# Scale and shift columns as matmuls on TensorE, and a new order of the first loads

## The diff under test

Four columns (two of scale, two of shift) are made by TensorE, as `wmod` block times the column of silu(c), straight into PSUM; `wmod` for sa and ca is stored untransposed for that. VectorE's products and sums for them go. The scale columns run between the first and the second group of fillers, the shift columns behind the first projection. `w_kv` leaves from ScalarE's queue in the place of x's first half, which leaves from SyncE's, ahead of the second half. The second group of fillers has 4, not 6.

```diff
-FIRST_FILL, SECOND_FILL = 8, 6
+FIRST_FILL, SECOND_FILL = 8, 4
 LOADS = [
-    ("x", 0, 1), ("wqkv", 0), ("wqkv", 1), ("SA",), ("x", 1), ("mask",), ("x", 2), ("angles", 0), ("x", 3),
+    ("x", 0, 0), ("x", 0, 1), ("wq",), ("SA",), ("x", 1), ("mask",), ("x", 2), ("angles", 0), ("x", 3),
 PE_ORDER = [
-    ("XT", 0, 0), ("wmean", 0), ("XT", 0, 1), ("wmean", 1), ("proj", 0, 0), ("wbias",), ("proj", 0, 1),
+    ("XT", 0, 0), ("wmean", 0), ("XT", 0, 1), ("wmean", 1), ("proj", 0, 0), ("sa",), ("proj", 0, 1), ("wbias",),
 DVE_ORDER = [
-    ("stats", 0), ("wc", 0), ("SA",), ("wc", 1), ("scales", 0), ("stats", 1), ("silu",), ("scales", 1),
+    ("stats", 0), ("wc", 0), ("wc", 1), ("SA",), ("scales", 0), ("stats", 1), ("silu",), ("scales", 1),
...
+                def columns(to, weights_, loaded):
+                    pe.wait_ge(loaded, 16)
+                    for j in range(KD):
+                        for k in range(KD):
+                            last = nc.tensor.matmul(to[:, j:j + 1], weights_[:, k, j * P:(j + 1) * P], s_cols[:, k:k + 1],
+                                                    start=(k == 0), stop=(k == KD - 1))
+                    return last
...
                 fill(FIRST_FILL)
+                pe.wait_ge(dve_silu, 1)
+                columns(ca_ps, wmodA_raw[:, MOD_A[CA] * KD:(MOD_A[CA] + 1) * KD, :], l_ca).then_inc(pe_ca, 1)
                 pe.wait_ge(dve_idle, 2)
...
+                    elif kind == "sa":
+                        columns(sa_ps, wmodA_raw[:, MOD_A[SA] * KD:(MOD_A[SA] + 1) * KD, :], l_sa).then_inc(pe_sa, 1)
...
-                act.dma_start(x_tok[:, 0, 0:2], io["x"][0][:, 0:2]).then_inc(l_x0[0], 16)
+                act.dma_start(w_kv[:], io["wkvT"]).then_inc(l_wkv, 16)
...
                 def shift_columns():
-                    dve.wait_ge(l_sa, 16)
-                    sa = modA_cols[:, MOD_A[SA], :]
-                    columns_of(SA, sa, wmodA_raw, MOD_A[SA], s_row_ps, products)
-                    nc.vector.tensor_copy(sa_rows[:], sa.unsqueeze(2).broadcast_to([P, KD, P])).then_inc(dve_sa, 1)
+                    dve.wait_ge(pe_sa, 1)
+                    nc.vector.tensor_copy(sa_rows[:], sa_ps.unsqueeze(2).broadcast_to([P, KD, P])).then_inc(dve_sa, 1)
...
-                dve.wait_ge(pe_srow, 1)
-                dve.wait_ge(l_ca, 16)
-                ca = modA_cols[:, MOD_A[CA], :]
-                columns_of(CA, ca, wmodA_raw, MOD_A[CA], s_row_ps, products)
-                nc.vector.tensor_scalar(ca_rows[:], ca.unsqueeze(2).broadcast_to([P, KD, P]), 1.0, 1.0 / D,
+                dve.wait_ge(pe_ca, 1)
+                nc.vector.tensor_scalar(ca_rows[:], ca_ps.unsqueeze(2).broadcast_to([P, KD, P]), 1.0, 1.0 / D,
...
-        "wmodA": np.stack([by_partition(mod[part].T) for part in ("sa", "ca")]),
+        "wmodA": np.stack([by_partition(mod[part]) for part in ("sa", "ca")]),
```

More of the change, by code:

```diff
@@ L207, in block_on_core @@
         s_row_ps = banks[3][:, 0:D]
+        ca_ps, sa_ps = banks[6][:, D:D + KD], banks[3][:, D:D + KD]
         y_banks = [(banks[5], banks[6]), (banks[3], banks[7])]
@@ L276, in block_on_core @@
         brow = keep("brow", [P, QKV])
-        products = [brow[:, k * D:(k + 1) * D] for k in range(KD)]
         c_cols, c_exp, c_sig, c_rec, s_cols = (keep(n, [P, KD]) for n in ("c_cols", "c_exp", "c_sig", "c_rec", "s_cols"))
-        mod_cols, modA_cols = keep("mod_cols", [P, 6, KD]), keep("modA_cols", [P, len(MOD_A), KD])
+        mod_cols = keep("mod_cols", [P, 6, KD])
         gb_size, s_row = keep("gb_size", [P, KD]), keep("s_row", [P, D])
@@ L302, in block_on_core @@
         s_gT, s_out, l_g = sem("s_gT"), sem("s_out"), [sem(f"l_g{e}") for e in range(E)]
+        dve_silu, pe_ca, pe_sa = sem("dve_silu"), sem("pe_ca"), sem("pe_sa")
         pe_srow, l_wga, pe_wmean, pe_wbias = sem("pe_srow"), sem("l_wga"), sem("pe_wmean"), sem("pe_wbias")
@@ L391, in _ @@
                         load_modulation(SA, l_sa)
-                    elif kind == "wqkv":
-                        to, source, loaded = ((w_kv, io["wkvT"], l_wkv), (w_q, io["wqT"], l_wq))[where[0]]
-                        sp.dma_start(to[:], source).then_inc(loaded, 16)
+                    elif kind == "wq":
+                        sp.dma_start(w_q[:], io["wqT"]).then_inc(l_wq, 16)
                     elif kind == "x":
@@ L1108, in _ @@
                 step(nc.vector.reciprocal(c_rec[:], c_sig[:]))
-                step(nc.vector.tensor_tensor(s_cols[:], c_cols[:], c_rec[:], ALU.mult))
+                nc.vector.tensor_tensor(s_cols[:], c_cols[:], c_rec[:], ALU.mult).then_inc(dve_silu, 1)
+                dve.wait_ge(dve_silu, 1)
                 dve.wait_ge(pool_ident, 2)
@@ L1112, in _ @@
                     nc.vector.tensor_scalar(s_diag[:, k, :], ident_sb[:], s_cols[:, k:k + 1], None, ALU.mult).then_inc(dve_diag, 1)
-                dve.wait_ge(pe_srow, 1)
-                dve.wait_ge(l_ca, 16)
-                ca = modA_cols[:, MOD_A[CA], :]
-                columns_of(CA, ca, wmodA_raw, MOD_A[CA], s_row_ps, products)
-                nc.vector.tensor_scalar(ca_rows[:], ca.unsqueeze(2).broadcast_to([P, KD, P]), 1.0, 1.0 / D,
+                dve.wait_ge(pe_ca, 1)
+                nc.vector.tensor_scalar(ca_rows[:], ca_ps.unsqueeze(2).broadcast_to([P, KD, P]), 1.0, 1.0 / D,
                                         ALU.add, ALU.mult).then_inc(dve_modA, 1)
-                nc.vector.tensor_scalar_add(mod_cols[:, CA, :], ca, 1.0)
-                nc.vector.tensor_scalar(mod_cols[:, CAQ, :], ca, 1.0, SCALE, ALU.add, ALU.mult)
-                nc.vector.tensor_scalar(caq_rows[:], ca.unsqueeze(2).broadcast_to([P, KD, P]), 1.0, SCALE / D,
+                nc.vector.tensor_scalar_add(mod_cols[:, CA, :], ca_ps, 1.0)
+                nc.vector.tensor_scalar(mod_cols[:, CAQ, :], ca_ps, 1.0, SCALE, ALU.add, ALU.mult)
+                nc.vector.tensor_scalar(caq_rows[:], ca_ps.unsqueeze(2).broadcast_to([P, KD, P]), 1.0, SCALE / D,
                                         ALU.add, ALU.mult).then_inc(dve_caq, 1)
@@ L1138, in _ @@
                     elif kind == "srow":
+                        dve.wait_ge(pe_srow, 1)
                         nc.vector.tensor_copy(s_row[:], s_row_ps).then_inc(dve_srow, 1)
```

## What the kernel has to compute

```python
mod = silu(c) @ wmod                      # sa, ca, ga, sb, cb, gb: 256 each
h = layernorm(x) * (1 + ca) + sa
x = x + clamp(ga) * attention(h)          # causal, 2 query heads, 1 key head, rope
h = layernorm(x) * (1 + cb) + sb
x = x + clamp(gb) * experts(h)            # 8 dense experts 256 -> 1024 -> 256, gelu, gated
```

## Baseline

| | |
|---|---|
| time, median of 3 runs | 268.59 us (268.32 to 306.9) |
| profiled execution: time | 268.2 us |
| profiled execution: span of the slowest core | 266.5 us (cores 265.4 to 266.5) |
| granted TensorE clock, core 0 | 1.000 |
| busy TensorE matmul (PE) | 260.7 us, 98% |
| busy VectorE (DVE) | 188.5 us, 71% |
| busy ScalarE (ACT) | 137.0 us, 51% |
| busy GpSimd (POOL) | 137.2 us, 51% |
| chain that ended last | PE 94%, DMA 3%, DVE 1% |

### Profiler output for the unedited kernel

The page is one execution under the profiler, slowest core; times in us unless marked ns, Lnnn a source line. Parts: engine busy times, 40 slices in busy tenths (PEclk is TensorE's granted clock), DMA queues, the critical chain, the costliest instruction groups (busy, mean ns, idle before and its releaser), DMA issues.

```text
span 266.5 us, 3906 instructions; the slowest of 8 cores (265.4 to 266.5 us)
## 1 busy us (share of the span) xinstructions
PE 260.7 (98%) x1344; PEld 219.6 (82%) x1347; DVE 188.5 (71%) x415; ACT 137.0 (51%) x261; POOL 137.2 (51%) x109
## 2 busy tenths in 40 slices
PE   8899999999999999999999999999999999999994
PEld 8777667788899999988888888888888888888884
DVE  2898988988479846987588468647838746845745
ACT  2264557387786476745353544445353544444350
POOL 1027947543038004475368738756665854873800
PEclk9999999999999999999999999999999999999999
DMA  5993000042022300422853584223142233222002
GB/s 123 315 326 112 0 0 1 2 159 85 2 77 81 82 0 4 156 82 71 211 194 124 106 163 164 81 79 113 52 153 79 79 109 130 81 79 79 0 2 79
DMA packets 9427, 25.52 MB, mean 96 GB/s; under 512 B 1696, under 2 KB 1984, under 8 KB 9408
## 3 DMA queue, kind: packets, MB, share of 16 engines
q1 hardware_dynamic: 9120, 24.75, 30.5%
q10 hardware_dynamic: 288, 0.52, 0.5%
HBM read 24.72 MB, written 0.54 MB: 95 GB/s over the span
## 4 chain that ended last, share of the span: by engine, by line
PE 94%; DMA 3%; DVE 1%; issue 1%; SPq 0%; DVEq 0%
PE bank L464 11%; PE bank L465 11%; PE bank L466 11%; PE bank L492 11%; PE bank L494 11%; PE bank L493 11%; PE bank L573 7%; PE bank L638 7%; PE bank L623 3%; DMA w_kv<-wkvT_dram 3%; PE bank L605 2%; PE bank L442 2%; PE bank L607 2%; PE bank L606 2%; PE bank L557 1%
## 5 line engine op out<-in xcount | busy, mean ns | idle before, releaser
L1076 DVE TENSOR_TENSOR h_lo<-g_sb,h_hi 128x512 fp32r<-128x512 f32 (+1 forms) x72 | 69.9, 979 | 52.1 <-ACT h_hi L791 51.7
L788 ACT ACTIVATE g_sb<-bank,b_cols 128x512 f32<-128x512 f32 (+1 forms) x72 | 46.3, 643 | 84.5 <-PE bank L466 83.8
L1261 POOL TENSOR_TENSOR w_lo<-w_raw,w_hi 128x512 fp32r<-128x512 f32 x32 | 42.3, 1321 | 87.7 <-DVE w_hi L1086 87.7
L492 PE MATMUL bank<-h_hi,w_hi 128*128 128x512 f32 (+1 forms) x152 | 54.3, 357 | 0.0
L493 PE MATMUL bank<-h_hi,w_lo 128*128 128x512 f32 (+1 forms) x152 | 54.0, 355 | 0.0
L494 PE MATMUL bank<-h_lo,w_hi 128*128 128x512 f32 (+1 forms) x152 | 54.0, 355 | 0.0
L464 PE MATMUL bank<-h_hi,w_hi 128*128 128x512 f32 (+1 forms) x144 | 53.6, 372 | 0.0
L465 PE MATMUL bank<-h_lo,w_hi 128*128 128x512 f32 (+1 forms) x144 | 52.7, 366 | 0.0
L466 PE MATMUL bank<-h_hi,w_lo 128*128 128x512 f32 (+1 forms) x144 | 52.6, 365 | 0.0
L1262 POOL TENSOR_TENSOR w_lo<-w_raw,w_hi 128x512 fp32r<-128x512 f32 x32 | 47.7, 1491 | 0.0
L791 ACT ACTIVATE h_hi<-bank,b_cols 128x512 fp32r<-128x512 f32 (+1 forms) x72 | 45.9, 637 | 0.0
(11 more groups left out here) (180 smaller groups left out, 334.1 us busy)
## 6 DMA issues: line engine op xcount, KB each, us to landing
w_raw<-w_dram SPq DMA_DIRECT2D x32, 512.0 KB, 3.3
g_rows<-gates_scratch SPq DMA_DIRECT2D x8, 256.0 KB, 6.2
x_tok<-x_dram SPq DMA_DIRECT2D x3, 512.0 KB, 10.3
angles<-angles_dram SPq DMA_DIRECT2D x4, 256.0 KB, 13.3
wmodB_raw<-wmodB_dram SPq DMA_DIRECT2D x1, 768.0 KB, 13.0
wmodA_raw<-wmodA_dram ACTq DMA_DIRECT2D x1, 256.0 KB, 3.3
x_tok<-x_dram ACTq DMA_DIRECT2D x1, 256.0 KB, 6.0
x_tok<-x_dram SPq DMA_DIRECT2D x1, 256.0 KB, 5.8
```

Of the source, the lines that this page charges most:

```text
L492: nc.tensor.matmul(y, hi, h_hi[:, ring, tokens], start=(f == 0), stop=False)
L788: nc.scalar.activation(g_sb[:, u % G_RING, tokens], source, ACT.Gelu_apprx_tanh, bias=bias).then_inc(act_g, 1)
L1076: nc.vector.tensor_tensor(h_lo[:, u % H_RING, tokens], g_sb[:, u % G_RING, tokens], h_hi[:, u % H_RING, tokens].bitcast(F32), ALU.subtract ...
L1261: nc.gpsimd.tensor_tensor(w1_lo[:, slot], w1_raw[:, raw], w1_hi[:, slot].bitcast(F32), ALU.subtract)
```

## Timing with the edit

The edit cost 0.71% of the run time.

The changed kernel takes 270.43 us (median of 6 runs, 270.36 to 270.86), the one before 268.27 us beside it: a ratio of 1.0071 with a 95% interval of 1.0053 to 1.0089. It is slower by about 2 us, within 2%. One execution each of the kernel before and of the last experiment fell in a slower state of the chip (306.9 us); the ratios leave it out, and it moves the medians by less than 0.1 us.

A forecast was written before the change was run, and what follows sets the result against it. TensorE was taken to run almost without a gap from about 9 us, so only the first projection's start and the work behind it count: 268.59 - 0.2 + 1.1 = 269.5 us, range 267.8 to 270.6.

The forecast's parts named there:

- 0.2 us less ahead of the first projection: Key-weight wait ends, but x's second half and the centred weights let the projection start near 11.2, not 11.46 us.
- 1.1 us more behind it: Behind the first projection, four tiny fp32 shift-column matmuls on TensorE add 0.9 to 1.35 us, say 1.1.
- The scale columns and the fillers: On TensorE ahead of the first projection: added scale columns and two fillers fewer lie in slack, so no effect.
- The prices: TensorE record lengths assumed: 128 columns take 0.11 us (transposes) to 0.17 us (fillers).
- Four fillers for six: Second filler group, ahead of the first projection: 0.7 us less TensorE work, lying in slack.
- The shift columns between the projections: Eight records with a weight load each, between back-to-back projections, at 0.11 to 0.17 us a record: about 1.1 us added.
- The loads: Start: w_kv lands about 7 us, x's second half near 9.0 us; centred weights behind it then set the projection's start.
- The feared hold on VectorE: Shift columns delay VectorE's row scales and next statistics, TensorE idles: about 274.1 us; slower by over 2% had chance 0.03.

The follow-up runs named there:

- the last experiment: The changed kernel with scale columns 128 wide and the shift columns put back on VectorE: 268.34 us, ratio 0.9994 to the kernel before.

## Afterwards

### Why the prediction came near, and where its steps missed

The main cause of the slower time is twofold. About 1.1 us comes from the scale columns, four one-column matmuls put between the fillers: on five of eight cores of the profiled execution TensorE then stayed at the lower of its two levels (1.2 GHz, where equal records take about twice as long as at 2.4 GHz) until about 10 to 11 us. With the same matmuls 128 columns wide, and nothing else changed, the kernel took 269.30 us instead of 270.43. The other 1.0 us is the shift columns, eight more records between projections that run back to back: with these on VectorE as well, the time was 268.34 us, that of the kernel before. The split is not exact: with the shift columns alone on VectorE again the kernel took 269.88 us, so they account for 0.55 us and the width for 1.5 us if taken in that order.

- **The time was in the range, 270.43 for 269.5 us, but in part by luck.** The forecast was 0.2 us less ahead of the first projection and 1.1 us more behind it, a rise of 0.9 us; the measured rise is 2.2 us, and the time lies 0.2 us inside the upper end of the range (270.6 us). For core 0, from which the forecast was worked out, it comes near: that span grew by 0.7 us (266.5 to 267.2). It is the other cores that set the time.
- **The scale columns and the fillers were put at nothing, as lying in slack ahead of the first projection: this step failed.** The slack was that of core 0, the slowest before, which waited for key weights until 8.98 us. On core 3 before the change TensorE waited for nothing there: fillers, transposes and means followed each other without a gap into the projection at 10.26 us. All that was put there moved the projection, and after the change it started at 12.67 us, 2.41 us later instead of 0.2 us earlier. The time is that of the slowest of eight cores, so a wait that only half of the cores had (four were held by a load) is no slack.
- **The level of TensorE was left out of the sum.** The prices came from stretches in which it was rising or had risen (fillers at 2.03 us for 12 records, transposes at 0.11 us a record). After the change core 3 needed 0.214 us for a filler record where core 5 needed 0.111. The Trainium skill, "TensorE: Matmul & The Clock Gate", Part 1: The HAM clock gate, says that a gate passes half of the clock's pulses by default and that the array's activity lifts it. The ratio of 0.214 to 0.111 us agrees with the half; as to activity, core 3 was busy throughout by the profile (6.50 of 6.50 us from 4.90 to 11.40 us) and yet stayed at the lower level for most of that time, while the same matmuls with 128 columns let every core rise during or right behind them. By that page of the Trainium skill the moment of the rise varies from one execution to the next; the spans agree, as two to five cores of an execution end late (267.9 us or more) in the six executions of the changed kernel.
- **Four fillers for six: not the cause.** With six in the changed kernel it took 270.96 us, and three cores still rose late.
- **The shift columns between the projections: right in kind, the size a little high.** 1.1 us was forecast, the chain shows 0.79 us (0.10 us a record, for 0.11 to 0.17 in the forecast); putting them back on VectorE was worth 0.55 us by itself and 0.96 us with the wide scale columns.
- **The loads: right on core 0, with the times somewhat off.** The key weights left the chain, and the second half of x landed at 8.55 us (near 9.0 was forecast), behind it the centred weights and the projection, as forecast. The key weights were to land at about 7 us; the row given for their new place was that of SyncE's queue (5.8 us from issue), and on ScalarE's queue they took 6.7 us from their issue at 1.24 us, so to about 7.9 us. Core 0's projection started 0.6 us earlier, 10.87 instead of 11.46 us, for 0.2 us forecast, which no longer mattered, since other cores were slower.
- **The feared hold on VectorE did not reach TensorE.** VectorE waits 1.7 us for the shift columns, but behind them TensorE has the same two waits of 0.2 us as on this core before the change. These are the two views of waits of core 3 after the change, first VectorE's, then TensorE's (engine, line, released by, total us, times, longest):

```profile
DVE sa_rows L897 <- PE bank L509: 1.7, 1, 1.7
```

```profile
PE bank L619 <- ACT xT L743: 0.2, 1, 0.2
PE bank L619 <- DVE probs_even L953: 0.2, 1, 0.2
```

What stays open is why the width of these matmuls decides when the level rises, why some cores rise before and some after the one-column matmuls in one and the same execution, and whether the narrow matmuls would have been cheap behind the fillers; no run here set that moment or moved them there.

### What to carry to other kernels

Before calling a stretch slack, read the chain of every core: the slowest one may wait for a load while the others run TensorE back to back, and these set the time after the change. Matmuls of one column were not small here, where they stood ahead of the rise of TensorE's level: read the length of the same record on all cores, since busy share and granted clock did not show the loss. Work taken from an engine with idle time and put on the one that has none cost about its full length here (0.79 us in the chain, 0.55 and 0.96 us in the measured times), even though it was eight tiny records.

### What the runs showed of the hardware that was not expected

- The number of columns hardly showed in the length: at the lower level eight one-column records took 1.50 to 1.59 us, eight 128-column records 1.71 us. The weight loads beside the one-column records were busy for 1.78 us on core 3, so they may set the length; no run took the two apart. Widening cost 0.1 us there and gave back 0.45 us on the row of silu(c) and 0.8 us on the fillers right behind (core 3 narrow, core 6 wide).
- Two fillers more behind the narrow matmuls cost about 0.5 us by the medians (270.96 against 270.43 us); on the slowest core these four records ran at 0.213 us each.
- The granted clock read 1.00 in stretches where the records had about twice their later length (0.214 against 0.111 us); the length of equal records was the sign by which the level was read.
